# Splitting the scores into fp32r passes and reordering a fused attention and ternary FFN kernel

### What is the reference?

```python
xn = _layernorm(x, axis=-1)                       # x: (2, 512, 256)
x = x + _L0_attn_ref(xn, Wq, Wk, Wv, Wo) + _L0_ffn_ref(xn, W_up, W_gate, W_down)

# attention: 16 heads of 128, 4 key/value heads, rotary embedding on q and k
qf, kf = elu(q) + 1.0, elu(k) + 1.0
def step(carry, inp):                             # causal linear attention
    state, z = carry
    q_s, k_s, v_s = inp
    state = state + k_s[..., :, None] * v_s[..., None, :]
    z = z + k_s
    num = jnp.einsum('bhe,bhed->bhd', q_s, state)
    den = jnp.einsum('bhe,bhe->bh', q_s, z)[..., None] + EPS
    return ((state, z), num / den)
return out @ Wo.T

# ffn: the weights are quantised to three values
scale = jnp.mean(jnp.abs(w)) + EPS
wq = jnp.clip(jnp.round(w / scale), -1.0, 1.0) * scale
hidden = jax.nn.silu(xn @ wu.T) * (xn @ wg.T)     # 1024 wide
return hidden @ wd.T
```

### Which lines change?

1. Tile 0's transposed input is copied once from PSUM to SBUF in full precision (`x_full`), and the first of the two contraction halves of K for tile 0 is one plain fp32 product of that copy with the raw weights, instead of three fp32r products. The second half stays split.
2. `kt` and `qt` are no longer written: the feature maps stay in `feat`. ScalarE copies each of k3, q0, q1, q2, q3 to fp32r (`split_high`), GpSimd subtracts for the low part (`split_rest`), and a score is three fp32r products instead of one fp32 product. Masked scores lie over the keys of `feat`, the hidden layer's turned parts in the split tiles of q0 and q1.
3. The mean absolute values of up and gate come from one matmul with two columns and one `rescale`.
4. ScalarE centres tile 3. The orders of TensorE, VectorE, ScalarE and GpSimd are written anew, and the banks with them. The bytes loaded are the same.

```diff
+            def input_full(t):
+                dve.wait_ge(x_turned, through(X_TURNED, t))
+                v.tensor_copy(x_full[:, X_FULL.index(t)], ps(f"x{t}")[:, 0:DM].rearrange("p (c n) -> p c n", c=CT)
+                              ).then_inc(x_copied, 1)
...
+            def full(name, half, first=False, last=False):
...
+                mm = nc.tensor.matmul(ps(name), x_full[:, X_FULL.index(tile_of(name)), half], first_half(half),
+                                      start=first, stop=last)
...
+            def split_high(u):
+                act.wait_ge(featured, through(FEATURED, u))
+                s.activation(split_of(0, u), rotated_of(u), ACT.Copy).then_inc(high_split, 1)
...
+            def split_rest(u):
+                pool.wait_ge(high_split, through(HIGHS, u))
+                p.tensor_tensor(split_of(1, u), rotated_of(u), raw(split_of(0, u)), ALU.subtract).then_inc(low_split, 1)
...
             def score(g):
-                pe.wait_ge(featured, through(FEATURED, "k3", f"q{g}"))
+                pe.wait_ge(high_split, through(HIGHS, "k3", f"q{g}"))
+                pe.wait_ge(low_split, through(LOWS, "k3", f"q{g}"))
                 until_free(pe, f"c{g}")
-                nc.tensor.matmul(ps(f"c{g}"), kt[:, g], flat(qt[:, g]), start=True, stop=True).then_inc(scored, 1)
+                for low_k, low_q in ((0, 0), (1, 0), (0, 1)):
+                    mm = nc.tensor.matmul(ps(f"c{g}"), split_of(low_k, "k3")[:, g * P:(g + 1) * P], split_of(low_q, f"q{g}"),
+                                          start=(low_k, low_q) == (0, 0), stop=low_q == 1)
+                mm.then_inc(scored, 1)
...
             turn_x(0)
             fill(10)
+            full("k0", 0, first=True)
             turn_x(3)
             turn_x(2)
-            high("k0", halves=(0,))
+            turn_x(1)
             high("k0", halves=(1,))
-            low_input("k0")
+            low_input("k0", halves=(1,))
...
             sum_state(1)
             score(0)
-            turn("q2")
-            total(GATE)
-            score(1)
+            total(UP, 2)
+            turn("q1")
+            turn("q3")
             from_state(0)
             from_own(0)
...
+            score(1)
+            from_own(2)
+            total(DOWN)
+            from_state(3)
             from_own(1)
-            from_state(2)
-            from_own(2)
             score(3)
+            y_high(0, first=True)
             up(0)
```

More of the change, by code:

```diff
@@ L33 @@
 BANK = {
[5 rows of a table removed]
[5 rows of a table added]
 }
 BEFORE = {
[7 rows of a table removed]
[7 rows of a table added]
 }
 PROJECTED = [
-    "k0", "k3", "k2", "k1", "v1", "v3", "v2", "q0", "v0", "q1", "q2", "q3",
+    "k0", "k3", "k2", "k1", "v2", "v0", "q0", "v3", "v1", "q2", "q1", "q3",
 ]
 ROTATED = [
-    "k0", "k3", "k2", "k1", "q0", "q1", "q2", "q3",
+    "k0", "k3", "k1", "k2", "q0", "q2", "q1", "q3",
 ]
 ADDED = [
-    "k0", "k3", "k2", "k1", "q0", "q1", "q2", "q3",
+    "k0", "k3", "k1", "k2", "q0", "q2", "q1", "q3",
+]
+HIGHS = [
+    "k3", "q0", "q2", "q1", "q3",
+]
+LOWS = [
+    "k3", "q0", "q2", "q1", "q3",
 ]
 CLIPPED = [
-    "k0", "k3", "k2", "k1", "q0", "q1", "q2", "q3",
+    "k0", "k1", "k3", "k2", "q0", "q2", "q1", "q3",
 ]
 FEATURED = [
-    "k0", "k3", "k1", "k2", "q0", "q1", "q2", "q3",
+    "k0", "k3", "k2", "k1", "q0", "q2", "q1", "q3",
 ]
 TURNED = [
-    "k3", "q0", "q1", "q2", "q3",
+    "k3", "q0", "q2", "q1", "q3",
 ]
@@ L68 @@
 X_TURNED = [0, 3, 2, 1]
+X_FULL = [0]
 X_HIGH = [0, 3, 2, 1]
-X_LOW = [0, 2, 3, 1]
+X_LOW = [0, 3, 2, 1]
 SCALED_ROPE = [0, 3, 1, 2]
 STATES = [0, 1]
[L73 to L76, removed]
+STATES_READ = [0, 1]
+SCORED = [0, 2, 1, 3]
+MASKED = [0, 2, 1, 3]
+SUMMED = [0, 2, 1, 3]
 NORMED = [0, 2, 1, 3]
-O_TURNED = [2, 0, 1, 3]
-O_HIGH = [0, 2, 1, 3]
-O_LOW = [2, 1, 0, 3]
+O_TURNED = [0, 2, 1, 3]
+O_HIGH = [0, 2, 3, 1]
+O_LOW = [0, 2, 3, 1]
 HALVES_UP = [0, 1]
@@ L90 @@
 WO_SLOT = [2, 3, 4, 5]
-ON_ACT = []
+ON_ACT = [3]
+X_DMA = [0, 1, 1, 1]
 UNITS = ["k0", "k1", "k2", "k3", "q0", "q1", "q2", "q3"]
+HID_SLOT = [0, 1]
 WARM_UPS = 8
@@ L158, in build, with ps_total @@
         ps_warm, ps_y = bank[:, 7], bank[:, 7, 0:DM]
-        def ps_total(i):
-            return bank[:, 7, DM + i:DM + i + 1]
-        first_x_loaded, rest_x_loaded, rope_loaded = sem("first_x_loaded"), sem("rest_x_loaded"), sem("rope_loaded")
+        def ps_total(i, count):
+            return bank[:, 7, DM + i:DM + i + count]
+        x_loaded = {t: sem(f"x_loaded{t}") for t in sorted(set(X_DMA))}
+        rope_loaded = sem("rope_loaded")
         first_loaded = [sem(f"first_loaded{half}") for half in range(CT)]
@@ L173, in build @@
         centred = [sem(f"centred{t}") for t in range(TILES)]
-        x_turned, xt_hi, xt_lo, rope_scaled = (sem(n) for n in ("x_turned", "xt_hi", "xt_lo", "rope_scaled"))
+        x_turned, x_copied, xt_hi, xt_lo, rope_scaled = (
+            sem(n) for n in ("x_turned", "x_copied", "xt_hi", "xt_lo", "rope_scaled"))
         first_hi = [sem(f"first_hi{half}") for half in range(CT)]
@@ L214, in columns, with turned_x @@
             return slice(t * P, (t + 1) * P)
+        def turned_x(t):
+            if t in X_FULL:
+                return x_full[:, X_FULL.index(t)]
+            return ps(f"x{t}")[:, 0:DM].rearrange("p (c n) -> p c n", c=CT)
         def weights(low, i, half):
@@ L234, in until_free @@
                 kind, at = last[0], last[1:].strip("_")
-                if kind == "x":
+                if kind == "x" and int(at) in X_FULL:
+                    engine.wait_ge(x_copied, through(X_FULL, int(at)))
+                elif kind == "x":
                     engine.wait_ge(xt_lo, through(X_LOW, int(at)))
@@ L263, in _, with load_x @@
         def _(sp):
+            def load_x(t, count=1):
+                sp.dma_start(flat(x_in[:, t:t + count]), x[:, t * DM:(t + count) * DM]).then_inc(x_loaded[t], 16)
             def load_first(half):
@@ L314, in product @@
                     mm.then_inc(projected, 1)
+            def full(name, half, first=False, last=False):
+                if first:
+                    until_free(pe, name)
+                pe.wait_ge(x_copied, through(X_FULL, tile_of(name)))
+                pe.wait_ge(first_loaded[half], 16)
+                mm = nc.tensor.matmul(ps(name), x_full[:, X_FULL.index(tile_of(name)), half], first_half(half),
+                                      start=first, stop=last)
+                if last:
+                    mm.then_inc(projected, 1)
             def high(name, halves=(0, 1), last=False):
@@ L324, in high, with low_input, low_weights @@
                         pe.wait_ge(w_hi[chunk_of(name)], 1)
-                    product(name, 0, 0, half, first=half == 0, last=last and half == 1)
-            def low_input(name, last=False):
+                    product(name, 0, 0, half, first=half == 0, last=last and half == halves[-1])
+            def low_input(name, halves=(0, 1), last=False):
                 pe.wait_ge(xt_lo, through(X_LOW, tile_of(name)))
[L329 to L333, removed]
+                for half in halves:
+                    if name[0] == "k":
+                        pe.wait_ge(first_hi[half], 1)
+                    product(name, 1, 0, half, last=last and half == halves[-1])
+            def low_weights(name, halves=(0, 1), last=False):
+                for half in halves:
                     if name[0] == "k":
@@ L337, in low_weights, with total @@
                         pe.wait_ge(w_lo[chunk_of(name)], 1)
-                    product(name, 0, 1, half, last=last and half == 1)
-            def total(i):
-                pe.wait_ge(abs_done[i], 1)
+                    product(name, 0, 1, half, last=last and half == halves[-1])
+            def total(i, count=1):
+                for j in range(i, i + count):
+                    pe.wait_ge(abs_done[j], 1)
                 if i == 0:
                     pe.wait_ge(means_set, 1)
-                nc.tensor.matmul(ps_total(i), means, abs_sum[:, i:i + 1], start=True, stop=True).then_inc(total_done, 1)
+                else:
+                    pe.wait_ge(scaled, i)
+                nc.tensor.matmul(ps_total(i, count), means, abs_sum[:, i:i + count], start=True, stop=True
+                                 ).then_inc(total_done, count)
             def sum_state(i):
@@ L444, in down @@
                 blocks = tern[:, DOWN].rearrange("p a (j n) -> p (a j) n", n=DM)
-                for j in range(4 * c, 4 * c + 4):
+                for j in range(4):
                     for s in range(2):
-                        mm = nc.tensor.matmul(ps_y, hid_t[:, s, j], blocks[:, j], start=False,
-                                              stop=last and j == 4 * c + 3 and s == 1, skip_group_check=True)
+                        mm = nc.tensor.matmul(ps_y, hid_t(s, c)[:, j], blocks[:, 4 * c + j], start=False,
+                                              stop=last and j == 3 and s == 1, skip_group_check=True)
```

(217 more changed lines are left out.)

64 lines of the change are left out of this document (32 added, 32 removed), and 24 rows, old and new, of tables (BANK, BEFORE).

### What does the profiler show before the change?

How to read it: one execution, slowest core, us unless ns; L and a number is a source line. 1 busy time by engine, 2 the same in 40 slices (tenths; PEclk the granted TensorE clock), 3 DMA queues, 4 the chain that set the end, 5 groups by cost and what they waited for, 6 DMA issues and landing times.

```text
span 59.5 us, 963 instructions; the slowest of 8 cores (58.9 to 59.7 us)
## 1 busy us (share of the span) xinstructions
PE 53.6 (90%) x324; PEld 43.9 (74%) x324; DVE 39.7 (67%) x84; ACT 40.6 (68%) x56; POOL 34.8 (59%) x33
## 2 busy tenths in 40 slices
PE   0999939999789999999999999999999999999910
PEld 0337718788467788889976896986998889999900
DVE  3068905209999999999969982949929599920020
ACT  4502083808999999999999997399999998400000
POOL 5200039889999999991000299999769999000000
PEclk9999999999999999999999999999999999999999
DMA  0695999799989999999983000000000000000002
GB/s 0 173 205 138 282 356 319 245 353 289 319 330 397 353 308 347 319 339 344 344 286 140 0 0 0 0 0 0 17 0 0 0 0 0 0 0 0 0 2 86
DMA packets 2596, 9.36 MB, mean 157 GB/s; under 512 B 288, under 2 KB 544, under 8 KB 2208
## 3 DMA queue, kind: packets, MB, share of 16 engines
q1 hardware_dynamic: 2592, 9.31, 49.7%
HBM read 9.18 MB, written 0.13 MB: 156 GB/s over the span
## 4 chain that ended last, share of the span: by engine, by line
PE 67%; POOL 11%; DMA 10%; issue 3%; SPq 1%; ACT 1%; DVE 1%; POOLq 0%
PE bank L311 17%; DMA w_raw<-w_attn 10%; PE bank L404 10%; PE bank L428 6%; PE bank L390 6%; PE bank L398 6%; PE bank L383 6%; PE bank L355 5%; POOL w_split L843 4%; PE bank L363 4%; PE bank L447 3%; POOL w_split L838 3%; PE bank L370 3%; POOL rstd L850 2%; POOL rope_all L859 2%
## 5 line engine op out<-in xcount | busy, mean ns | idle before, releaser
L843 POOL TENSOR_TENSOR w_split<-w_raw,w_split 128x1024 fp32r<-128x1024 f32 x9 | 21.4, 2407 | 0.0
L311 PE MATMUL bank<-w_split,xt 128*128 128x512 f32 x72 | 18.3, 401 | 1.6 <-ACT w_split L716 1.0
L311 PEld LDWEIGHTS bank<-w_split,xt 128*128 128x128 f32 x72 | 12.9, 188 | 5.1 <-issue 1.2
L722 ACT ACTIVATE w_split<-w_raw 128x1024 fp32r<-128x1024 f32 x9 | 9.4, 1057 | 1.9 <-DMA w_raw<-w_attn 1.9
L871 POOL TENSOR_SCALAR t_raw<-t_raw,inverse 128x2048 f32<-128x2048 f32 x3 | 6.0, 1985 | 6.6 <-DVE inverse L595 6.6
L573 DVE TENSOR_TENSOR bank<-bank,rope_all 128x512 f32<-128x512 f32 x8 | 5.6, 695 | 2.1 <-POOL rope_all L859 2.0
L760 ACT ACTIVATE tern<-t_raw,neg_round 128x2048 fp32r<-128x2048 f32 x3 | 6.0, 1997 | 1.3 <-POOL t_raw L871 1.3
L838 POOL TENSOR_TENSOR w_split<-w_raw,w_split 128x512 fp32r<-128x512 f32 x2 | 2.5, 1288 | 6.6 <-ACT w_split L716 6.6
L404 PE MATMUL bank<-w_split 128*128 128x256 f32 x48 | 6.2, 286 | 0.0
L404 PEld LDWEIGHTS bank<-w_split 128*128 128x128 f32 x48 | 5.9, 191 | 0.0
L756 ACT ACTIVATE tern<-t_raw 128x2048 fp32r<-128x2048 f32 x3 | 5.7, 1904 | 0.0
(11 more groups left out here) (68 smaller groups left out, 84.9 us busy)
## 6 DMA issues: line engine op xcount, KB each, us to landing
w_raw<-w_attn SPq DMA_DIRECT2D x9, 512.0 KB, 12.1
t_raw<-w_ffn SPq DMA_DIRECT2D x3, 1024.0 KB, 16.2
w_raw<-w_attn SPq DMA_DIRECT2D x2, 256.0 KB, 6.0
x_in<-x SPq DMA_DIRECT2D x1, 384.0 KB, 3.4
rope_all<-rope SPq DMA_DIRECT2D x1, 258.0 KB, 6.4
x_in<-x SPq DMA_DIRECT2D x1, 128.0 KB, 2.3
out<-x_in SPq DMA_DIRECT2D x1, 128.0 KB, 1.9
```

Source lines behind the costliest of these rows:

```text
L311: mm = nc.tensor.matmul(ps(name), xt[:, s, half, columns(tile_of(name))], weights(low, chunk_of(name), half), start=first, stop=last)
L722: s.activation(split(0, i), w_raw[:, i], ACT.Copy).then_inc(w_hi[i], 1)
L843: p.tensor_tensor(split(1, i), w_raw[:, i], raw(split(0, i)), ALU.subtract).then_inc(w_lo[i], 1)
```

### How long did it take before?

| | before |
|---|---|
| time, median of 3 runs | 62.9 us (62.66 to 63.19) |
| profiled execution, its time | 62.18 us |
| its span, slowest core | 59.7 us (cores 58.9 to 59.7) |
| granted TensorE clock, mean | 0.998 to 1.000 on every core |
| PE busy | 53.9 us (90%), 324 instructions |
| PEld busy | 43.8 us (73%) |
| DVE busy | 40.3 us (67%) |
| ACT busy | 40.4 us (68%) |
| POOL busy | 34.9 us (58%) |
| chain that ended last | PE 68%, POOL 12%, DMA 10% |
| DMA | 9.36 MB |

### What was expected?

TensorE was taken as the bound: scores 0.6, K 0.6, means 0.1 us and a partly gone 0.4 us wait save about 1.5 us; ScalarE's delay leaves 0.6 to 0.8. Forecast 62.2 us, range 61.3 to 63.2.

### What happened to the run time?

The kernel now needs 2.9% less time.

| | before | after |
|---|---|---|
| time | 62.66 to 63.19 us | 60.94 and 61.13 us |
| ratio after to before | | 0.971 (0.963 to 0.979) |
| profiled execution: time, slowest span | 62.18, 59.7 us | 61.13, 59.1 us |
| its cores | 58.9 to 59.7 us | 57.8 to 59.1 us, median 58.1 |
| start of the first score, median of the cores | 30.73 us | 29.63 us |

The kernel became 2.9% faster as measured: 1.8 us of time.

A forecast was written before the change was run, and what follows sets the result against it.

The forecast's parts named there:

- TensorE bounds the kernel from 16.7 us on: Where the change acts, TensorE is busy without a gap from 16.7 us on; ScalarE is full in the same stretches.
- K's products would give 0.6 us: Tile 0's K: three products leave TensorE's full stretch, one 0.86 us fp32 pass enters the early weight wait; 0.6 us net.
- a weight wait of 0.4 us would partly go: TensorE: a wait of 0.4 us for the splitting of weights would be partly gone.
- the early terms: K's products, 0.6 us net, and the weight-splitting wait of 0.4 us partly gone.
- Scores would give 0.6 us: Four scores on TensorE: three fp32r passes, 0.71 us, replace plain fp32 at 0.86 us; 4 x 0.15 = 0.6 us saved.
- the strongest counter-case of the prediction: First and last scores wait for copy and subtraction, then the up product; 1 us more than saved, 63.7 us; slower over 1%: 0.13.
- ScalarE would take 0.8 us back: Before up's signs: 3.6 us net added work, 1.3 us absorbed; signs end near 42.6 instead of 40.5 us, delaying up products.
- the 0.6 to 0.8 that was forecast: Gain at the kernel's end, near 56.5 instead of 57.1 us: 0.6 to 0.8 us, half of what TensorE saves.

### Why was the prediction right or wrong?

The prediction was 62.2 us with a range of 61.3 to 63.2, and 0.52 for faster by over 1%. The direction was right; the executions, 60.94 and 61.13 us, lie just under the range, and the gain was 2.9% (2.1 to 3.7) where 1.1% was forecast. The step that failed is ScalarE's: it was to take back 0.8 us of what TensorE saves, by holding the first up product, and took nothing. The scores' term of 0.6 us failed too and gave 0.1. The two misses partly cancel, so that the gain in the spans came out near the forecast by luck; the rest of the time gained lies outside the spans.

**Main cause.** The change lets TensorE reach the first score 1.1 us sooner, at 29.63 us instead of 30.73, and the end moves by the same 1.1 us. In the kernel before GpSimd worked almost without a pause from 8.0 to 16.5 us, at K's two low halves, the deviations, the rotary tables and V's low weights, and TensorE waited for its last link. The plain fp32 product takes three fp32r products (0.7 us) from TensorE, stands itself in the early wait for weights, and makes the first low half unnecessary for tile 0; GpSimd's new order uses this and does the deviations and tile 0's rotary table ahead of that half. TensorE then runs from K's arrival with no wait for GpSimd, or one of 0.2 us on two cores, where it waited 0.16 to 0.59 us before. Neither part does it alone: with the plain product in the old order the first score started at 30.77 us, and with the new order and the split product (its low half subtracted at once) at 30.94 us. Together the two are worth 1.1 us; of the 1.3 us that the product is worth within the new order, about half is TensorE's three products and half a stall of 0.73 us for K's low halves. The orders of TensorE and of GpSimd were changed together, and no run tells which of them is needed.

**TensorE bounds the kernel from 16.7 us on: right.** From the first score to the end the stream took 25.85 us before and 25.88 after, on every core within 0.1 us.

**K's products would give 0.6 us, and a weight wait of 0.4 us would partly go: the sizes were right, a condition was missing.** The prediction put the three products into the stretch where TensorE is busy without a gap. They lay ahead of it, ahead of a wait for GpSimd; put into the old order, the plain product moved TensorE's restart only from 16.50 to 16.54 us on the same core. They count only once GpSimd's chain is shortened too, which no step of the prediction says. That the early terms add up to about the 1.1 us measured is luck in this respect.

**Scores would give 0.6 us: mis-sized.** They gave 0.1. With plain scores in the changed kernel the stretch from the first score to the end took 25.98 us, with split ones 25.88; against the kernel before (25.85) even that is gone. The price of a split score was right, 0.69 or 0.70 us where nothing holds it, against 0.86. But two of the four wait for GpSimd's subtractions, which stand behind the rounding of up's weights: they start 0.10 us behind the ends of these subtractions on every core, and the waits cost 0.6 us. That is the strongest counter-case of the prediction, at the second and third score instead of the first and last, and at 0.6 us, enough to eat the saving and not to turn the sign. By the Trainium skill, "FP8 and Floating Point Precision", section "TensorE Precision Notes", true fp32 takes four passes through the array; the rows show 0.86 us against 0.235 for one fp32r product, 3.7 times, so three passes for one fp32 product leave little to gain, and the copies and subtractions have to be free.

**ScalarE would take 0.8 us back: wrong.** The prediction added 3.6 us of work ahead of the signs of up, took off 1.3 us of waiting, put their end at 42.6 us instead of 40.5, and let the first up product wait for them. They ended at 40.6 us (median of the cores), and TensorE came to the first up product by itself, 0.9 us later, at 41.5; the 14 us of TensorE work behind it then end at 55.5, as measured. With one more copy of 0.62 us put ahead of the signs they ended 0.4 us ahead of that product, nothing behind them moved, and the kernel took 60.9 us.

The 2 us between 42.6 and 40.6 have three parts. The largest is that ScalarE's queue moves with TensorE: against the first score the signs did fall back by 1.7 us (they began 7.2 us behind it before and 8.9 after), but the first score itself came 1.1 us sooner, which the prediction left out of ScalarE's times. When tile 0's first half was split again and the first score of core 0 came 1.1 us later (30.99 us instead of 29.89), ScalarE's sum for up came 1.1 us later as well (26.10 instead of 24.98). Another 0.5 us is the core: 40.5 us was read on the slowest one, the median was 40.0. The last 0.4 us is work counted too high: instructions of ScalarE with nothing to wait for start closer together than they last. The timeline of core 4 of the changed kernel:

```profile
23.23 0.60 ACT L788 ACTIVATE feat<-bank 128x512 f32<-128x512 f32 x1
23.73 0.62 ACT L830 ACTIVATE turned_split<-feat 128x512 fp32r<-128x512 f32 x1
24.25 0.63 ACT L796 ACTIVATE feat<-feat 128x512 f32<-128x512 f32 x1
24.77 1.90 ACT L811 ACTIVATE tern<-t_raw 128x2048 fp32r<-128x2048 f32 x1
```

A copy of 0.62 us occupies 0.52 us of the queue. Five copies are 2.6 us and not 3.1. And a copy between the clip and the exponential of one tile hides the wait between the two: 0.63 us from clip to exponential in the kernel before (27.01 to 27.64 us on core 4), here 0.50 and 0.52 for two instructions.

**The size of the time.** The spans' gain is 1.1 us in the profiles and 0.7 on the chip where both kernels ran as copies, near the 0.6 to 0.8 that was forecast; the times of these copies are 0.5 us apart. The rest of the measured 1.8 us, some 0.7 us, lies outside every span. An unchanged copy of the kernel before, measured like a changed one, comes out 0.5 us shorter as well (ratio 0.991), so most of it is not the change's. What it is stays open.

### What carries over to other kernels?

An engine that is busy for 90% of the span can still be held at one place by a chain through another; work taken from ahead of that wait is worth nothing until the chain is shortened too. So follow the chain of waits to the start before pricing saved instructions. An engine that is off the chain is fed by the one on it: give its times relative to an event of the other, and not as times of the old trace. A gap in a chain shows one wait; compare the start of every instruction with the end of what it needs to find the hidden ones. A precise product of raw operands can be worth more for the preparation it makes unnecessary than for its own time. For a queue that is full, add start-to-start distances, not durations.

### What did the runs show that was not expected?

- The same code, measured as the kernel before and as a changed kernel, differed by 0.9% (0.4 to 1.3%) in time, with mean core spans of 59.54 and 59.45 us. A difference under 1% needs a copy of the reference as a control, or the spans.
- The arrival of K's second half varied from core to core by over 1.2 us in one execution (core 3 of the changed kernel at 9.52 us; on core 1 ScalarE was splitting it by 8.3), and the core where it came last set the slowest span.
- TensorE's stream from the first score to the end differed by at most 0.1 us between the eight cores of a kernel; the scatter of the spans stems from what lies before it.
